# Another order for the work of the first token group on ScalarE, GpSimd and VectorE

**Profiler page.** How to read it: one execution, slowest core, us unless ns; L and a number is a source line. 1 busy time by engine, 2 the same in 40 slices (tenths; PEclk the granted TensorE clock), 3 DMA queues, 4 the chain that set the end, 5 groups by cost and what they waited for, 6 DMA issues and landing times.

```text
span 322.6 us, 4001 instructions; the slowest of 8 cores (320.0 to 322.6 us)
## 1 busy us (share of the span) xinstructions
PE 315.4 (98%) x1427; PEld 261.0 (81%) x1427; DVE 211.1 (65%) x311; ACT 162.3 (50%) x263; POOL 196.8 (61%) x180
## 2 busy tenths in 40 slices
PE   8999999997999999999999999999999999999996
PEld 5997888686888888888888888888888888888885
DVE  4759988999735876777424695789521586765113
ACT  2689779733724359525604438833802437842000
POOL 3756999998983189544870358745790328746410
DMA  6999303230025031040024013040014000000002
GB/s 178 274 312 304 107 3 131 65 130 2 0 98 165 0 130 68 0 130 1 13 94 154 2 59 137 0 133 0 1 65 156 41 0 3 0 0 0 2 33 98
DMA packets 11475, 24.92 MB, mean 77 GB/s; under 512 B 1216, under 2 KB 1472, under 8 KB 10944
## 3 DMA queue, kind: packets, MB, share of 16 engines
q1 hardware_dynamic: 11456, 24.67, 23.4%
HBM read 20.46 MB, written 4.21 MB: 76 GB/s over the span
## 4 chain that ended last, share of the span: by engine, by line
PE 76%; DVE 8%; ACT 7%; DMA 4%; issue 3%; SPq 1%; ACTq 0%; DVEq 0%
PE psum L964 25%; PE psum L965 25%; PE psum L966 25%; DMA w_raw<-weights 4%; ACT w_hi L436 2%; DVE w_lo L745 1%; DVE y_raw L789 1%; ACT ex L514 1%; ACT pair_hi L439 1%; ACT psum L516 1%; DVE y_raw L768 1%; DVE xn L725 1%; DVE y_raw L786 1%; SPq L222 1%; ACT psum L464 1%
## 5 line engine op out<-in xcount | busy, mean ns | idle before, releaser
L964 PE MATMUL psum<-pair_hi,w_hi 128*128 128x512 f32 x304 | 118.7, 391 | 2.3 <-DVE w_lo L745 1.7
L965 PE MATMUL psum<-pair_lo,w_hi 128*128 128x512 f32 x304 | 118.3, 389 | 0.0
L966 PE MATMUL psum<-pair_hi,w_lo 128*128 128x512 f32 x304 | 118.3, 389 | 0.0
L964 PEld LDWEIGHTS psum<-pair_hi,w_hi 128*128 128x128 f32 x304 | 57.1, 188 | 15.8 <-issue 2.0
L966 PEld LDWEIGHTS psum<-pair_hi,w_lo 128*128 128x128 f32 x304 | 57.1, 188 | 11.8
L965 PEld LDWEIGHTS psum<-pair_lo,w_hi 128*128 128x128 f32 x304 | 57.1, 188 | 11.6
L514 ACT ACTIVATE ex<-psum,vecs 128x512 f32<-128x512 f32 x32 | 24.7, 773 | 51.1 <-PE psum L966 51.1
L271 POOL TENSOR_TENSOR pair_lo<-pair_raw,pair_hi 128x512 fp32r<-128x512 f32 x32 | 42.4, 1342 | 10.4 <-ACT pair_hi L439 10.4
L768 DVE TENSOR_TENSOR_SCAN y_raw<-ones,carry,psum 128x512 f32<-128x512 f32 x32 | 39.2, 1268 | 0.6
L319 POOL TENSOR_TENSOR y_raw<-y_raw,qq 128x512 f32<-128x512 f32 x16 | 21.0, 1310 | 20.5 <-DVE qq L775 19.7
L316 POOL COPY carry<-y_raw 128x2 f32<-128x2 f32 x16 | 3.4, 215 | 47.9 <-DVE y_raw L768 47.9
(11 more groups left out here) (78 smaller groups left out, 492.8 us busy)
## 6 DMA issues: line engine op xcount, KB each, us to landing
res<-x_tok SPq DMA_DIRECT2D x16, 256.0 KB, 3.4
res<-x_t SPq DMA_DIRECT2D x4, 1024.0 KB, 5.0
out_t<-res SPq DMA_DIRECT2D x15, 256.0 KB, 2.1
w_raw<-weights SPq DMA_DIRECT2D x3, 1024.0 KB, 15.1
w_raw<-weights SPq DMA_DIRECT2D x2, 1536.0 KB, 22.1
xn<-x_t SPq DMA_DIRECT2D x6, 512.0 KB, 5.8
rows<-stat_rows SPq DMA_DIRECT2D x3, 512.0 KB, 3.8
w_raw<-weights SPq DMA_DIRECT2D x4, 256.0 KB, 6.1
```

Of the source, the lines that this page charges most:

```text
L964: pe.matmul(to, w_hi[:, n, c], hi[:, c], start=(c == 0), stop=False)
L965: pe.matmul(to, w_hi[:, n, c], lo[:, c], start=False, stop=False)
L966: return pe.matmul(to, w_lo[:, n, c], hi[:, c], start=False, stop=(c == CB - 1))
```

**Old kernel.**

| what | before |
|---|---|
| time, median of 3 runs | 323.23 us (322.32 to 324.52) |
| profiled execution, its time | 324.34 us |
| its slowest core's span | 322.6 us |
| PE busy | 315.4 us (98%) |
| DVE, POOL, ACT busy | 211.1, 196.8, 162.3 us |
| mean of one matmul 128x512 | 0.39 us (they overlap) |
| mean of one exponential (L514) and of its relu (L516) | 0.77 and 0.75 us |
| mean of the k feature's sum (L757) | 0.69 us |
| mean of one scan (L768) | 1.27 us |
| mean of one shift (L741) | 0.74 us |
| mean of one low part on GpSimd (L271) | 1.34 us |

**Computes.**

```python
xn = layernorm(x)
# attention: 16 heads of 32
q, k, v = split(xn @ Wqkv.T + bqkv)
q = elu(q * scale) + 1;  k = elu(k * scale) + 1
kv_cumsum, k_cumsum = cumsum(k * v, axis=1), cumsum(k, axis=1)
y = q * kv_cumsum / clip(sum_head(q * k_cumsum), EPS, None)
attn = y @ Wproj.T + bproj
# feed-forward, with the token before
x_prev = shift(xn, 1)
xr = mu_r * xn + (1 - mu_r) * x_prev
xk = mu_k * xn + (1 - mu_k) * x_prev
ffn = sigmoid(xr @ W_r.T) * (relu(xk @ W_k.T) ** 2 @ W_v.T)
out = x + attn + ffn
```

**Patch.** It touches group 0 only. On ScalarE the first `xk_before` calls stand ahead of `w_high(4)`, the roundings of xk and the first k, v and q features stand between the weight roundings that followed, and `half_relu` and `ka_high` of the f jobs are spread among `w_high(12)` to `w_high(17)`. `w_low(7)` and `w_low(8)` go from VectorE to GpSimd, behind its xk low parts; `w_low(9)` stands behind the first q row. On VectorE `divide(0, 1)` moves from behind the statistics' transpose to right behind the last `ka_whole`, ahead of the xr shifts; the variance of the next group moves ahead of the second shift, and `k_whole(0, 2)` ahead of the third.

```diff
-W_LO_POOL = [0, 1, 2, 3, 4, 5, 10, 11, 12, 13, 14, 15, 16, 17, 19, 21, 23, 25, 27]
+W_LO_POOL = [0, 1, 2, 3, 4, 5, 7, 8, 10, 11, 12, 13, 14, 15, 16, 17, 19, 21, 23, 25, 27]
@@ GpSimd
             for c in range(CB):
                 xk_low(0, c)
+            w_low(7)
+            w_low(8)
             times_q(0, 0)
@@ ScalarE
-            w_high(4)
             xk_before(0, 0)
             xk_before(0, 1)
-            w_high(5)
+            w_high(4)
             xk_before(0, 2)
             xk_before(0, 3)
-            for c in range(CB):
-                w_high(6 + c)
-                xk_high(0, c)
+            xk_high(0, 0)
+            w_high(5)
+            xk_high(0, 1)
+            w_high(6)
+            xk_high(0, 2)
+            k_feature(0, 0)
+            xk_high(0, 3)
+            v_evict(0, 0)
+            w_high(7)
+            q_feature(0, 0)
+            w_high(8)
+            w_high(9)
+            k_feature(0, 1)
+            v_evict(0, 1)
             w_high(10)
-            k_feature(0, 0)
-            v_evict(0, 0)
+            q_feature(0, 1)
             w_high(11)
-            q_feature(0, 0)
-            k_feature(0, 1)
+            half_relu(0, 0)
+            ka_high(0, 0)
             w_high(12)
             w_high(13)
-            v_evict(0, 1)
+            half_relu(0, 1)
+            ka_high(0, 1)
             w_high(14)
             w_high(15)
-            q_feature(0, 1)
+            half_relu(0, 2)
+            ka_high(0, 2)
             w_high(16)
             w_high(17)
-            half_relu(0, 0)
-            ka_high(0, 0)
-            half_relu(0, 1)
-            ka_high(0, 1)
-            half_relu(0, 2)
             half_relu(0, 3)
-            ka_high(0, 2)
             xr_before(0, 0)
@@ VectorE
             w_low(6)
-            w_low(7)
-            w_low(8)
-            w_low(9)
             k_whole(0, 0)
             running_sums(0, 0)
             q_whole(0, 0)
+            w_low(9)
             k_whole(0, 1)
...
             ka_whole(0, 1)
+            row_stats(1, 0)
             ka_whole(0, 2)
-            row_stats(1, 0)
             row_stats(1, 1)
             ka_whole(0, 3)
+            divide(0, 1)
+            row_stats(1, 2)
             token_shift(0, 0, xr_prev, VEC_MU_R, xr_done)
-            row_stats(1, 2)
+            row_stats(1, 3)
+            row_variance(1)
             token_shift(0, 1, xr_prev, VEC_MU_R, xr_done)
-            row_stats(1, 3)
+            k_whole(0, 2)
             token_shift(0, 2, xr_prev, VEC_MU_R, xr_done)
-            row_variance(1)
-            k_whole(0, 2)
             token_shift(0, 3, xr_prev, VEC_MU_R, xr_done)
             running_sums(0, 2)
             q_whole(0, 2)
             stats_transpose(1)
-            divide(0, 1)
             w_low(18)
```

**Estimate beforehand.** TensorE was taken to bound the kernel, with at most some 3 us to win. Delayed xr shifts leave block 22's wait and slip all behind it by 0.8 us: 323.2 + 0.8 = 324.0 us, range 321.8 to 325.8.

**After the run.** New time over old: 1.0061, so slower.

| what | before | after |
|---|---|---|
| time, median | 322.56 us | 324.88 us |
| ratio of the times | | 1.0061, 95% interval 1.0048 to 1.0075 |
| profiled execution: slowest core's span | 322.6 us | 323.2 us |
| profiled execution: median of the eight cores' spans | 320.4 us | 321.8 us |
| TensorE begins block 17 (w0), median of the cores | 58.1 us (57.8 to 59.2) | 59.5 us (59.3 to 59.7) |

The kernel is slower by 0.0061 x 322.56 = 2.0 us; the ratio is that of the executions in which no die ran at a lower clock, the two medians are those of all executions. The two last lines of the table are read from the trace of every core, as the start of the block's first matmul.

What follows compares the result with a forecast made beforehand.

Steps and rivals of the forecast that it cites:

- the side: Whole kernel: slower, 324.0 us from 323.2 us; within 1% at 0.91, slower by over 1% at 0.05.
- only small gaps are open: Group 0 on TensorE: waits of 1.7, 0.3 and about 0.6 us, so the change wins at most some 3 us.
- the 3 us that the forecast saw: Group 0 on TensorE: upper limit of the win from closing the waits at blocks 22, 16, 17 and the first running sum.
- The head of the change: Start of group 0: xk_lo starts sooner, first k row's sums end about 1.2 us earlier, a 0.3 to 0.5 us gap goes.
- The division delays the first shift to 48 us: VectorE's xr shifts: the 3 us division moves the first from 44.94 to about 48 us, the second to about 50.3.
- the k row the third to 54.4 us: VectorE's third xr shift: also waits for the k feature row and its sum, so moves by about 6 us.
- The two delays add up: xr shifts: division and k row together put GpSimd's third xr_lo near 56.3 instead of about 55.3 us.
- TensorE passes block 17 about 1 us later: Block 17 in group 0: its low part on GpSimd ends near 60.1 instead of 59.1 us, delaying TensorE about 1 us.
- all behind it slips by 0.8 us: Everything behind block 22 slips by about 0.8 us, the amount added to 323.2 us.
- Block 22's low part at 74.1 us: VectorE, 5 us late with the sums, reaches it at 73.3 + 0.8 = 74.1 us; the 1.7 us wait stays.

**Why the forecast had the side right and the size wrong.**

The main cause of the measured outcome: xr reaches TensorE late. VectorE's xr shifts were put behind the second division, and the third of them also behind the k row's sum, which needs a k feature of ScalarE that itself stands behind the second shift. The four shifts, at 44.9, 46.4, 47.9 and 50.6 us before, came at 47.9, 49.7, 53.8 and 55.3 us (each on the slowest core of its profile). GpSimd then sat idle for 1.42 us ahead of the third and fourth low parts, and block 17 began 1.4 us later on the median core (58.1 to 59.5 us). The median of the cores' spans moved by as much, from 320.4 to 321.8 us. With the k row's sum alone moved back behind the third shift block 17 began at 58.3 us, and the kernel took as long as before (ratio to the kernel before 1.0007, 0.9997 to 1.0016).

Point by point, as the forecast had it:

- *TensorE bounds the kernel and only small gaps are open.* Right: what the change moved were waits of TensorE inside group 0. But the gaps were sized on the profiled core, which is the slowest. It had waits of 1.7 us (block 22) and 0.3 us (behind the first running sum) that most other cores did not have, or not to that size: seven of eight showed 0.4 or 0.5 us at block 22. On a typical core, number 2, the waits up to block 17 and ahead of block 22 were 0.8 and 0.6 us (from the start of blocks 16 and 21 to that of the next it took 3.52 and 3.28 us there, where a block without a wait takes 2.72), so half of the 3 us that the forecast saw.
- *The head of the change (xk ahead of the weights on ScalarE, two weight low parts from VectorE to GpSimd) wins 0.3 to 0.5 us, as GpSimd starts on xk sooner and the first k row's sums end 1.2 us earlier.* The sums did end earlier, by 2.6 us on the median core (30.5 to 27.9 us), but only two cores before, the profiled one among them, had the wait of 0.3 us behind them. On the profiled core before, ScalarE had waited 1.10 us for the weights of block 4, and all behind it ran about 1 us later than on six of the others; with xk ahead of that rounding no core waits there. On the other cores GpSimd begins xk's low parts later than before, not sooner (21.8 to 22.2 us instead of 20.9 to 21.5), and makes up for it by doing the four in 5.5 instead of 6.5 us. With the head alone kept the median core began block 17 at 57.6 instead of 58.1 us, so the head is worth about what was forecast there, but the time of the slowest core did not change (ratio 1.0008, 0.9992 to 1.0024). The Trainium skill (Perfetto Trace Analysis, Optimizing Scalar/DVE Operations) says that GpSimd and VectorE share a read port of SBUF, so that moving work between the two might not help. The trace fits the port: beside VectorE's three weight low parts (4.92 us for the three, where the one just ahead of them took 0.69) GpSimd's four took 6.54 us, and without them 5.51 us.
- *The division delays the first shift to 48 us and the second to 50.3 us, the k row the third to 54.4 us.* Right within 0.7 us: 47.9, 49.7 and 53.8 us.
- *The two delays add up.* Right in that it takes both, and on this all hangs; but they are not a plain sum. Before, GpSimd had 4.2 us in hand: on the profiled core the third high part of xr was ready at 51.07 us, and GpSimd, busy with its own list, took it up at 55.31 us. On the median core that high part was ready at 50.0 us before, at 54.3 us with the division alone ahead of the shifts, at 54.0 us with the k row's sum alone ahead of the third, and at 55.5 us with both. Either alone uses up what GpSimd had in hand and no more (it then waits 0.2 us at most), and block 17 began at 58.3 and 58.0 us; both together leave the 1.4 us. But with the division back in its old place and the k row's sum still early, what VectorE does behind the shifts was late and held up block 18 instead, TensorE waited 2.4 us there (1.1 us of it since that low part itself took 1.76 instead of 0.65 us, begun behind one on GpSimd), and the kernel was slower still (median span 323.6 instead of 321.8 us; ratio to before 1.0071, 1.0049 to 1.0094).
- *TensorE passes block 17 about 1 us later, and all behind it slips by 0.8 us.* This is the term that was mis-sized. The 0.8 us was not worked out from a row, and the 1 us was taken from the slowest core before, where block 17's low part ended at 59.1 us; on six of the eight cores it ended at 57.7 to 58.3 us. After, all eight cores begin the block within 0.4 us of each other, near 59.5 us. So a typical core lost 1.4 us, not the 0.8 us of the forecast, and the time rose by 2.0 us. That the 324.0 us of the forecast still came within 0.9 us of the 324.88 measured is in part luck: it started from 323.2 us, the median of three executions of the kernel before, where the median of 17 is 322.56 us.
- *Block 22's low part at 74.1 us, its wait of 1.7 us not removed.* Met on the profiled core (73.98 us, 1.7 us), but by luck. Before, VectorE was late there since its low part of block 18 took 1.78 us on that core alone, where a product on GpSimd had begun ahead of it, and 0.68 us on the others. After, it took 0.65 us on every core; VectorE had caught up, and then waited 1.21 us for the next group's tokens, which was not foreseen. Six of the eight cores began block 22's low part at 72.2 to 72.8 us and TensorE waited 0.5 us there. The two cores that waited for the tokens have spans of 322.9 and 323.2 us; one or a few cores have such spans in most executions, and the slowest core sets the time. Issuing the tokens some 2 us earlier in the kernel after cut the slowest core's excess over the median from 1.2 to 0.55 us and the time from 324.9 to 324.2 us.

What stays open: 1.4 us of the 2.0 us are accounted for at block 17, on a typical core. The other 0.6 us lie in the slowest core, and they rest on which executions of the kernel before are taken. In the 17 that the result is taken from its median was 322.56 us; the time is 1.7 to 1.9 us above the slowest span wherever both are known, so its slowest core was near 320.8 us (an estimate), 0.4 us above the median core. In the executions beside the later runs the same kernel took 323.4 and 323.5 us, and its slowest core was 1.2 us above its median, as in the kernel after; beside these the loss would be some 1.4 us. Why the kernel before had a late core less often in the first set is not shown, nor what made one late in the others: in its one trace the longest wait for the tokens is 0.5 us, without effect on block 22. In the kernel after the wait for the tokens does not come from the later load of the statistics rows: with their transpose moved up by 4 us, three of eight cores still waited for the tokens.

**What to carry to other kernels.**

Before moving work ahead of a chain that feeds the matrix engine, write down for each link of the chain which engine it waits for; a step that waits for a second engine, which itself waits for an earlier link, adds its whole round trip; here that and the division together used up the 4.2 us that GpSimd had in hand, and 1.4 us more. Read the sizes of waits from several cores: the slowest core of a profile has waits that the rest do not have, and a gain or loss priced there may be off by as much as it is large. And moving back one of two delays in series can cost more than leaving both, since the work that was moved lands on the next block instead, as here with the division on block 18.

**What the runs showed of the hardware.**

With the division alone put back to where it stood before, behind the statistics' transpose, TensorE waited 2.4 us ahead of block 18, and on six of the eight cores its clock then fell. Windows of the slowest core (from and to, length, us, then busy time and count of PE, PEld, DVE, ACT and POOL, granted clock, share and GB/s of DMA):

```profile
62.00:63.00 1.00, 0.00 (x0) 0.00 (x0) 1.00 (x1) 1.00 (x3) 1.00 (x2) 1.00 0.08 12
63.00:64.00 1.00, 0.48 (x2) 0.46 (x3) 0.98 (x2) 0.87 (x2) 1.00 (x2) 1.00 0.96 287
64.00:65.00 1.00, 1.00 (x4) 0.83 (x4) 0.88 (x2) 0.00 (x0) 1.00 (x2) 0.66 0.67 221
65.00:66.00 1.00, 1.00 (x4) 0.72 (x4) 1.00 (x1) 0.42 (x1) 0.90 (x1) 0.50 0.26 53
66.00:67.00 1.00, 1.00 (x4) 0.81 (x3) 1.00 (x2) 1.00 (x3) 0.00 (x0) 0.50 0.86 178
67.00:68.00 1.00, 1.00 (x5) 0.77 (x4) 1.00 (x3) 1.00 (x3) 0.26 (x2) 0.63 0.90 303
```

From about 64.3 to 67.7 us the granted clock is 0.50, that is 1.2 instead of 2.4 GHz, and the block of that time took 4.4 us (63.5 to 67.9 us) instead of 2.7. The other two cores kept the full clock after the same wait. The Trainium skill (TensorE: Matmul & The Clock Gate, Part 1: The HAM clock gate) gives these two levels as the states of the clock gate, the lower one for an engine that has been idle and the full one for one that has been busy; the trace agrees, with 0.50 in the two windows that lie wholly inside the stretch and the fall behind the wait of 2.4 us on six cores, though not on the other two. In the end the lower clock cost little: block 22 began at 75.4 to 76.1 us on the six cores and at 75.6 us on the two, where TensorE, being ahead, waited another 1.1 us for VectorE. In the profiled execution of the kernel after, whose waits were 1.7 us and less, the mean granted clock was 0.999 or more on all cores.

A second thing shows in every trace. VectorE's subtraction for the low part of block 18 (128x512, two inputs) took 0.65 to 0.69 us on the 47 traced cores where GpSimd's operation of the same size began behind it, if only by 0.03 us. It took 1.75 to 1.78 us on the nine where GpSimd's had begun 0.3 to 0.5 us ahead of it: the profiled core of the kernel before, and all eight with the division alone put back. So which of the two began first was worth 1.1 us to VectorE here.
